# Moving the gate and up products, the identity matmuls and the release of PSUM banks in a fused attention and FFN kernel

### What is the reference?

```python
# x: (4, 4096, 2048) f32; 32 channels of 64; hidden 2048, inner 8192
xn = layernorm(x)
q, k, v = split(einsum('nlck,cki->nlci', xn.reshape(N, L, 32, 64), Wqkv) + bqkv)
scores = einsum('nlcd,nled->nldce', q, k) / 8      # per token and per feature d: 32 x 32
attn = softmax(scores, axis=-1)
ctx = einsum('nldcm,nlcd->nldm', attn, v)
s = einsum('nlck,ko->nlco', ctx.T, Wout) + bout
gate = silu(xn @ w_gate_int8 * s_gate)
up = xn @ w_up_int8 * s_up
g = silu((gate * up) @ w_down_int8 * s_down)
y = x + s * g
```

### What was edited?

The products of a unit run one unit later and are no longer side by side: the first unit's two are set after the scores and after the subtraction, a second unit's after the first and the second halving. The small product `weight` moves up between the halvings. The buffers `gs`, `us` and `sig` each get one more piece. TensorE starts a unit when the fourth step of ScalarE for the unit before last is done, instead of the sixth. The identity matmuls go from the slot's start to its middle, behind the projection.

```diff
-        sig = sb("sig", [128, 2 * TT], BF16)
-        gs = sb("gs", [128, 3 * TT], BF16)
-        us = sb("us", [128, 2 * TT], BF16)
+        sig = sb("sig", [128, 3 * TT], BF16)
+        gs = sb("gs", [128, 4 * TT], BF16)
+        us = sb("us", [128, 3 * TT], BF16)
...
             for t in range(NG + 3):
                 if t % 8 == 0 and t < NG:
                     maxima(t // 8)
+                fused = []
+                while n_fuse < NU and n_fuse <= slot_of(t) - 2:
+                    fused.append(n_fuse)
+                    n_fuse += 1
                 if t < NG:
                     scores(t)
+                for u in fused[:1]:
+                    fuse_gate(u)
+                if t < NG:
+                    subtract(t)
+                for u in fused[:1]:
+                    fuse_up(u)
...
-                while n_fuse < NU and n_fuse <= slot_of(t) - 1:
-                    fuse_math(n_fuse)
-                    n_fuse += 1
...
                 if 0 <= t - 1 < NG:
-                    tree(t - 1)
+                    halve1(t - 1)
+                for u in fused[1:]:
+                    fuse_gate(u)
+                if t >= 3:
+                    weight(t - 3)
+                if 0 <= t - 1 < NG:
+                    halve2(t - 1)
+                for u in fused[1:]:
+                    fuse_up(u)
+                if 0 <= t - 1 < NG:
+                    halve3(t - 1)
                 if t >= 3:
                     weigh(t - 3)
...
                 if u >= 2:
-                    e.wait_ge(a_ffn, 6 * (u - 1))
+
+                    e.wait_ge(a_ffn, 6 * (u - 2) + 4)
...
             for u in range(NSLOT):
-                for t in GROUPS_AT[u]:
-                    if 0 <= t - 2 < NG:
-                        sums(t - 2)
                 if u < NU:
                     unit_start(u)
...
                             for t in GROUPS_AT[u]:
                                 if 0 <= t - 5 < NG:
                                     project(t - 5)
+                                if 0 <= t - 2 < NG:
+                                    sums(t - 2)
...
                     for t in GROUPS_AT[u]:
                         if 0 <= t - 5 < NG:
                             project(t - 5)
+                        if 0 <= t - 2 < NG:
+                            sums(t - 2)
                     down_block(2 * (u - NU) + 1)
```

More of the change, by code:

```diff
@@ L203, in build_program @@
         d_wd = [sem(f"d_wd{i}") for i in range(4)]
-        d_fst = [sem(f"d_fst{i}") for i in range(3)]
+        d_fst = [sem(f"d_fst{i}") for i in range(4)]
         d_sp0 = [sem(f"d_sp0_{i}") for i in range(8)]
@@ L305, in store_fuse @@
                 e.dma_start(out=fuse_d[tt, :, m * TT:(m + 1) * TT],
-                            in_=gs[:, (u % 3) * TT:(u % 3 + 1) * TT]).then_inc(d_fst[u % 3], 16)
+                            in_=gs[:, (u % 4) * TT:(u % 4 + 1) * TT]).then_inc(d_fst[u % 4], 16)
             def store_s(s):
@@ L315, in load_fuse @@
                     last = max(u for u, (m, t, ld) in enumerate(UNITS) if t == 0 and m // 16 == q)
-                    for i in range(3):
-                        n = len([u for u in range(last + 1) if u % 3 == i])
+                    for i in range(4):
+                        n = len([u for u in range(last + 1) if u % 4 == i])
                         e.wait_ge(d_fst[i], 16 * n)
@@ L321, in load_fuse @@
                     if q == 0 and tt == 1:
-                        for i in range(3):
-                            e.wait_ge(d_fst[i], 16 * len([u for u in range(NU) if u % 3 == i]))
+                        for i in range(4):
+                            e.wait_ge(d_fst[i], 16 * len([u for u in range(NU) if u % 4 == i]))
                     e.wait_ge(p_wd, ((tt - 1) * 4 + 3) * 16 + q * 4 + 4)
@@ L437, in evict_unit @@
             def evict_unit(u):
-                m, b, g = UNITS[u][0], u % 2, u % 3
+                m, b, g, r = UNITS[u][0], u % 2, u % 4, u % 3
                 e_b = e32[:, b * TT:(b + 1) * TT]
@@ L446, in evict_unit @@
                 o = e.activation(gs[:, g * TT:(g + 1) * TT], gate, AF.Identity, scale=sg_c[:, m:m + 1])
-                if u >= 3:
-                    o._wait_ge(d_fst[g], 16 * (u // 3))
+                if u >= 4:
+                    o._wait_ge(d_fst[g], 16 * (u // 4))
                 o.then_inc(a_ffn, 1)
@@ L451, in evict_unit @@
                              scale=-1.0)._wait_ge(a_ffn, 6 * u + 1).then_inc(a_ffn, 1)
-                o = e.activation(us[:, b * TT:(b + 1) * TT], up, AF.Identity, scale=su_c[:, m:m + 1])
-                if u >= 2:
-                    o._wait_ge(v_fuse, 2 * (u - 1))
+                o = e.activation(us[:, r * TT:(r + 1) * TT], up, AF.Identity, scale=su_c[:, m:m + 1])
+                if u >= 3:
+                    o._wait_ge(v_fuse, 2 * (u - 2))
                 o.then_inc(a_ffn, 1)
                 e.activation(e_b, e_b, AF.Ln, bias=ones_c[:, :])._wait_ge(a_ffn, 6 * u + 3).then_inc(a_ffn, 1)
-                e.activation(sig[:, b * TT:(b + 1) * TT], e_b, AF.Exp,
+                e.activation(sig[:, r * TT:(r + 1) * TT], e_b, AF.Exp,
                              scale=-1.0)._wait_ge(a_ffn, 6 * u + 5).then_inc(a_ffn, 1)
@@ L468, in evict_down @@
                     e.wait_ge(v_fuse, 2 * NU)
-                    e.wait_ge(d_fst[n], 16 * len([u for u in range(NU) if u % 3 == n]))
+                    e.wait_ge(d_fst[n], 16 * len([u for u in range(NU) if u % 4 == n]))
                 elif n < 48:
@@ L583, in evict_q, with fuse_gate @@
                 o._wait_ge(p_q, x + 1).then_inc(v_q, 1)
-            def fuse_math(u):
-                b, g = u % 2, u % 3
+            def fuse_gate(u):
+                b, g = u % 3, u % 4
                 g_v = gs[:, g * TT:(g + 1) * TT]
@@ L589, in fuse_math, with fuse_up @@
                                 ALU.mult)._wait_ge(a_ffn, 6 * (u + 1)).then_inc(v_fuse, 1)
+            def fuse_up(u):
+                b, g = u % 3, u % 4
+                g_v = gs[:, g * TT:(g + 1) * TT]
                 e.tensor_tensor(g_v, g_v, us[:, b * TT:(b + 1) * TT],
@@ L642, in scores @@
                     [128, 2, NE, 64])
-                m4 = smax[:, i * 128:(i + 1) * 128].rearrange(
-                    "p (i n) -> p i n", i=2).unsqueeze(2).broadcast_to([128, 2, NE, 64])
                 if t >= 6:
@@ L647, in scores, with subtract @@
                 e.tensor_tensor(ev, q4, k4, ALU.mult).then_inc(v_S, 1)
+            def subtract(t):
+                s, i = t // 8, t % 8
+                ev = E_b[:, (t % 6) * 4096:(t % 6 + 1) * 4096].rearrange("p (i e n) -> p i e n", i=2, e=NE)
+                m4 = smax[:, i * 128:(i + 1) * 128].rearrange(
+                    "p (i n) -> p i n", i=2).unsqueeze(2).broadcast_to([128, 2, NE, 64])
                 if i == 0:
@@ L650, in scores, with halve1 @@
                 e.tensor_tensor(ev, ev, m4, ALU.subtract)._wait_ge(v_S, t + 1).then_inc(v_msub, 1)
-            def tree(t):
+            def halve1(t):
                 ev = E_b[:, (t % 6) * 4096:(t % 6 + 1) * 4096].rearrange("p (i f) -> p i f", i=2)
                 l1 = zl1[:, :].rearrange("p (i f) -> p i f", i=2)
-                l2 = zl2[:, :].rearrange("p (i f) -> p i f", i=2)
-                l3 = zl3[:, (t % 2) * 512:(t % 2 + 1) * 512].rearrange("p (i f) -> p i f", i=2)
                 if t:
@@ L662, in tree, with halve2 @@
                                 ALU.add)._wait_ge(a_exp, t + 1).then_inc(v_l1, 1)
+            def halve2(t):
+                l1 = zl1[:, :].rearrange("p (i f) -> p i f", i=2)
+                l2 = zl2[:, :].rearrange("p (i f) -> p i f", i=2)
                 if t:
@@ L666, in tree, with halve3 @@
                                 ALU.add)._wait_ge(v_l1, t + 1).then_inc(v_l2, 1)
+            def halve3(t):
+                l2 = zl2[:, :].rearrange("p (i f) -> p i f", i=2)
+                l3 = zl3[:, (t % 2) * 512:(t % 2 + 1) * 512].rearrange("p (i f) -> p i f", i=2)
                 if t >= 2:
@@ L670, in tree, with weight @@
                                 ALU.add)._wait_ge(v_l2, t + 1).then_inc(v_l3, 1)
-            def weigh(t):
+            def weight(t):
                 s, i = t // 8, t % 8
                 o = (s % 2) * 4096 + 3072 + i * 128
-                ev = E_b[:, (t % 6) * 4096:(t % 6 + 1) * 4096].rearrange("p (i e n) -> p i e n", i=2, e=NE)
                 if t:
@@ L679, in weigh @@
                                 ALU.mult)._wait_ge(a_rz, 2 * (t + 1)).then_inc(v_u, 1)
+            def weigh(t):
+                ev = E_b[:, (t % 6) * 4096:(t % 6 + 1) * 4096].rearrange("p (i e n) -> p i e n", i=2, e=NE)
                 u4 = u_b[:, :].rearrange("p (i n) -> p i n", i=2).unsqueeze(2).broadcast_to([128, 2, NE, 64])
@@ L694, in vector_engine @@
                 if u >= 2:
-                    fuse_math(u - 2)
+                    fuse_gate(u - 2)
+                    fuse_up(u - 2)
                 if u < 4:
```

### Where does the old version spend its time?

The page is one execution under the profiler, slowest core; times in us unless marked ns, Lnnn a source line. Parts: engine busy times, 40 slices in busy tenths (PEclk is TensorE's granted clock), DMA queues, the critical chain, the costliest instruction groups (busy, mean ns, idle before and its releaser), DMA issues.

```text
span 3432.8 us, 43107 instructions; the slowest of 8 cores (3383.1 to 3432.8 us)
## 1 busy us (share of the span) xinstructions
PE 3167.0 (92%) x14848; PEld 1339.3 (39%) x14848; DVE 2875.1 (84%) x3060; ACT 2440.4 (71%) x3025; POOL 428.9 (12%) x638
## 2 busy tenths in 40 slices
PE   7788999999899999999998999999998998999997
PEld 1333333344334334333343443434443443344443
DVE  4667778899899899898999789999986997999952
ACT  3677777888888888888888777875644564556542
POOL 0011111000000000000000000001211221121220
PEclk9989988999999999999999889999988999999999
DMA  6655665454544454444454443458869888879866
GB/s 193 218 174 180 186 189 152 105 130 101 129 111 129 111 132 114 129 108 117 111 135 112 123 109 99 113 134 253 234 186 285 235 238 281 239 225 279 241 199 212
DMA packets 241956, 579.15 MB, mean 169 GB/s; under 512 B 19664, under 2 KB 134352, under 8 KB 220752
## 3 DMA queue, kind: packets, MB, share of 16 engines
q0 software_dynamic: 91008, 391.70, 42.6%
q1 hardware_dynamic: 150736, 184.69, 17.1%
HBM read 231.88 MB, written 92.27 MB: 94 GB/s over the span
## 4 chain that ended last, share of the span: by engine, by line
PE 48%; DVE 23%; issue 13%; ACT 9%; DMA 7%; SPq 0%; DVEq 0%; POOL 0%; ACTq 0%; POOLq 0%
PE pb L779 16%; PE pb L781 15%; PE pb L807 11%; DVE E_b L647 6%; DVE zl L661 4%; DVE E_b L650 4%; DVE zl L665 2%; DMA y_fm<-fin 2%; PE pb L830 2%; DMA fin<-s_d 2%; DMA wring<-wd_pk 1%; ACT E_b L497 1%; PE pb L764 1%; ACT e L442 1%; PE pb L818 1%
## 5 line engine op out<-in xcount | busy, mean ns | idle before, releaser
L779 PE MATMUL pb<-xn,wring 128*128 128x512 bf16 x4096 | 1621.9, 396 | 32.0 <-ACT sig L457 20.8
L781 PE MATMUL pb<-xn,wring 128*128 128x512 bf16 x4096 | 1618.9, 395 | 0.0
L497 ACT ACTIVATE E_b<-E_b 128x4096 bf16<-128x4096 bf16 x256 | 924.3, 3610 | 397.2 <-DVE E_b L650 396.7
L807 PE MATMUL pb<-xn,wring 128*128 128x512 bf16 x4096 | 955.7, 392 | 20.1 <-DMA wring<-wd_pk 14.1
L779 PEld LDWEIGHTS pb<-xn,wring 128*128 128x128 bf16 x4096 | 412.1, 101 | 593.7 <-issue 234.8
L647 DVE TENSOR_TENSOR E_b<-qkv 128x4096 bf16<-128x4096 bf16 x256 | 584.9, 2285 | 31.6 <-PE pb L830 31.6
L807 PEld LDWEIGHTS pb<-xn,wring 128*128 128x128 bf16 x4096 | 399.9, 100 | 532.4 <-issue 154.1
L650 DVE TENSOR_TENSOR E_b<-E_b,smax 128x4096 bf16<-128x4096 bf16 x256 | 586.7, 2292 | 8.9
L681 DVE TENSOR_TENSOR E_b<-E_b,u_b 128x4096 bf16<-128x4096 bf16 x256 | 586.7, 2292 | 8.7
L781 PEld LDWEIGHTS pb<-xn,wring 128*128 128x128 bf16 x4096 | 412.9, 101 | 464.3 <-issue 105.2
L908 POOL DMA_DIRECT2D E_b<-E_b x256 | 225.6, 881 | 1511.6 <-DVE E_b L681 1393.0
(11 more groups left out here) (68 smaller groups left out, 1928.4 us busy)
## 6 DMA issues: line engine op xcount, KB each, us to landing
E_b<-E_b POOLq DMA_DIRECT2D x256, 512.0 KB, 5.2
wring<-wd_pk POOLq DMA_DIRECT2D x256, 512.0 KB, 5.4
wring<-wgu_pk POOLq DMA_DIRECT2D x100, 1024.0 KB, 6.0
fuse_d<-gs SPq DMA_DIRECT2D x256, 128.0 KB, 1.7
qkv<-qkv_d SPq DMA_DIRECT2D x32, 1024.0 KB, 6.8
xn<-fuse_d SPq DMA_DIRECT2D x16, 2048.0 KB, 10.7
qkv_d<-fin SPq DMA_DIRECT2D x48, 512.0 KB, 6.9
fin<-x_fm SPq DMA_DIRECT2D x64, 256.0 KB, 4.5
```

The lines of the kernel that those rows point to most:

```text
L497: e.activation(ev, ev, AF.Exp)._wait_ge(v_msub, t + 1).then_inc(a_exp, 1)
L779: e.matmul(pb[2 * (u % 2)][:, 0:TT], wring[:, w + c * 128:w + (c + 1) * 128], rv, start=(c == 0), stop=(c == CH - 1))
L781: o = e.matmul(pb[2 * (u % 2) + 1][:, 0:TT], wring[:, w + (CH + c) * 128:w + (CH + c + 1) * 128], rv, start=(c == 0), stop=(c == CH - 1))
L807: o = e.matmul(pb[jj][:, 0:TT], wring[:, (b % 4) * 2048 + mi * 128:(b % 4) * 2048 + (mi + 1) * 128], xn[:, q * 8192 + mi * TT:q * 8192 + ( ...
```

### What were the times without the change?

| | |
|---|---|
| median time | 3411.16 us |
| profiled execution | 3434.38 us, span 3432.8 us on its slowest core (core 2) |
| spans of the 8 cores | 3383.1 to 3432.8 us |
| busy: TensorE, VectorE, ScalarE, GpSimd | 92%, 84%, 71%, 12% |
| mean granted clock of TensorE | 0.945 to 0.967 |

### Faster or slower?

Faster: a run takes 4.9% less time than it did.

The kernel after took 3246.32 us (median of 4 runs, 3225.53 to 3292.07); the ratio to the kernel before is 0.9506, 95% interval 0.9413 to 0.9599. In some executions of either kernel the cores of one die are granted a lower clock for long; the ratios, and the times given for the experiments, leave those executions out, and where one was profiled, a core of the other die is read. Each ratio is to executions of the kernel before taken beside those of the run.

A forecast was written before the change was run, and what follows sets the result against it. TensorE was taken to bound the kernel, only just, with VectorE nearly as full. Terms of 75, 15 and 15 us less 10 charged gave 95 us saved, so 3316 us, range 3260 to 3385.

The forecast's parts named there:

- The loop: Between TensorE and VectorE: product ahead of halvings, halvings wanted at next slot's start; wider room should remove most of 92.4 us.
- The bank release: At TensorE's unit start, 500 to 2250 us: freeing banks earlier serves the 20.5 us wait for ScalarE's sixth step.
- The sum, first term: TensorE's waits for last halving (71.9 us) and bank (20.5 us), 500 to 2250 us: 75 of 92.4 us saved.
- The sum, second term: TensorE's granted clock: fewer drops after long waits give about 15 us; 10 us charged for longer stretches at 0.81.
- The sum, third term: Down stage: TensorE waits 38.8 us for the last halving, VectorE as full there; 15 us saved.
- the strongest way to the other side: Down stage: VectorE lags, 14.1 us wait behind GpSimd's weight loads grows tenfold, longer at 0.81; 3440 us; slower 0.06.
- The direction: Whole kernel: faster by over 2% given 0.72, within 2% 0.22, slower 0.06.
- VectorE had room: VectorE in the units is no floor yet: 359.34 and 362.87 us busy of 400 leave about 9%.

### Why was the prediction right in its direction and too small in its size?

- **The main cause is that the gate and up products run one unit later on VectorE.** With that alone, in the kernel before, the time fell to 0.9571 of it (3248.97 us); with the products put back in time and place and everything else of the change kept, the larger buffers too, to 0.9858; with the whole change to 0.9506. The gains, 4.3, 1.4 and 4.9%, have intervals too wide to say by themselves how the parts add up. The waits say that the rest mostly removes what the later products remove too: with these alone TensorE's wait for the halvings was 8.0 us in place of 64.9.
- **How it works.** In the kernel before, VectorE came to a gate product before ScalarE had finished that unit's sigmoid and stood still (150.9 us between 500 and 2100 us). The next group's subtraction came late; ScalarE, in program order, waited for it ahead of its exponential (156.5 us) and took the next unit out of its banks late, so that unit's sigmoid was late too. With the products alone one unit later those two waits fell to 4.6 and 38.1 us, and TensorE's wait for the halvings from 64.9 to 8.0.
- **The loop was named, but with the wrong partner.** The prediction said that VectorE and TensorE wait for each other, because the halvings are wanted at the slot's start, and that the later products and the mid-slot identity matmuls together widen the room. The runs show the loop between VectorE and ScalarE, and the later products as what opens it. With the products put back and the identity matmuls left in mid-slot, TensorE waited only 10.4 us for the halvings and yet most of the gain was gone: it waited 43.5 us for ScalarE's fourth step instead, and ScalarE 172.9 us for the subtraction. With the identity matmuls back at the slot's start in the units and the rest of the change kept, the down blocks began at 2147.8 us on the core read, as in the kernel after (2148.4).
- **The bank release was credited with the 20.5 us of waits for the sixth step; with the products later it is worth nothing.** With TensorE again waiting for the sixth step, and the rest of the change kept, the kernel still took 0.9501 of the time before, and that wait was 0.5 us in place of 20.5. Those waits were late evictions, which the later products cured: with these alone 3.0 us were left. The early release alone, in the kernel before, was not tried.
- **The sum, first term: 75 of 92.4 us of waits was near.** Both rows went, on all eight cores between 500 and 2100 us. The credit was wrong in part: it was shared among the later products, the identity matmuls' place and the bank release, and the later products alone left 11.0 us of 85.4 (core 6 of that run, core 2 before).
- **The sum, second term: the clock was mis-sized.** 15 us were taken for fewer drops, and 10 charged for a denser TensorE at 0.81, 5 net. Between 500 and 2100 us core 1 issued 7222 matmuls before and core 6 7909 after; at the pace of after, 7222 take 1600 x 7222 / 7909 = 1461 us. Of the 139 us above that, 97 are waits, and the other 42 go with the granted clock, which rose from 0.98 to 1.00. On core 2, with 7099 matmuls at 0.95, the same sum gives 88 and 76 us. But some 42 of these 76 lie in 250 us (500 to 587.5 and 1887.5 to 2050) in which core 2 was granted 0.81 while it waited for nothing: it issued 1026 matmuls there, 208 us at the pace of after. Core 1 had no such stretch, and no run shows that the change removes them. So it was 34 to 42 us where 5 were reckoned. A 0.98 stood in the rows of before; what it lacks to 1.00, times the 1503 us busy, would have given some 30.
- **What that leaves.** 95 us were forecast, and 4.9% are some 168 us of 3411. On core 1 the units ended 173 us earlier, where the first two terms make 80. Of the 93 us between, 37 are the clock and 22 are waits; the other 34 lie before 500 and after 2100 us and were not broken down.
- **The sum, third term: 15 us in the down stage did not come.** From the first to the last down matmul it took 1043.5 and 1049.1 us after (cores 0 and 6), 1044.8 and 1049.2 before. The wait for the halvings did fall from 35.4 to 10.3 us (core 2 before, core 6 after, some 1050 us of down blocks each), but the wait for weights rose from 14.1 to 35.8 and that for pair additions from 6.8 to 15.8. With the identity matmuls back at the slot's start in the down blocks alone, they were 35.3, 10.5 and 9.0 us, and the stage as long, 1039.7 to 1048.7 us. This is the mechanism that the prediction named as the strongest way to the other side, weight loads that GpSimd issues behind pair additions that wait for VectorE; it grew two and a half times, not tenfold, and took back what the place gave. GpSimd's own wait for VectorE ahead of the pair additions bears it out: 129.6 us before, 210.7 after, 126.9 with the identity matmuls put back.
- **The range, 3260 to 3385 us, lies above the median of 3246.32 us;** as a ratio it begins at 0.956, inside the measured interval (0.9413 to 0.9599). The direction, faster by over 2%, held. VectorE had room, as said: it went from 89% busy (core 2) to 95% (core 6) between 500 and 2100 us (1424.26 and 1524.72 of 1600).

### What carries over to other kernels?

When several engines wait for each other in fixed program order, look for the instruction that waits earliest in the loop and give its input one more iteration; the waits of the other engines, and rows that look like costs of their own, can go with it. Price a removed TensorE wait together with the granted clock of its stretch: what that clock is short of 1.00, times the busy time, may return as well, but not where the clock was low while TensorE waited for nothing. Where an instruction is moved to spare one wait, read the other rows of that stage: if another wait for the same late engine stands behind it, it only changes its name.

### What did the runs show of the hardware?

After a wait of 2.89 us TensorE's matmuls of 512 columns started 0.42 to 0.43 us apart, and from 1508.24 us on 0.22 us apart: the two levels of its clock, 1.2 and 2.4 GHz. The Trainium skill, "TensorE: Matmul & The Clock Gate", section "Wait — 56ns, not 53.3ns?", states 426.7 and 215.7 ns for them, and this trace agrees.

In the profiled executions of the kernels before and after, a busier TensorE was not granted a lower clock: between 500 and 2100 us it was 0.95 with 1511.65 us busy (core 2, before), and 1.00 with 1600.00 us busy (core 6, after). Cores 2 to 5 of the kernel before were granted 0.81 from 500 to 575 us, and cores 2 and 3 again from 1900 to 2050 us, fully busy each time; in the kernel after all eight cores had 1.00 from 500 to 2100 us. What sets and ends such a stretch is left open.
